# Pair interactions of 32 embeddings: another schedule for the former tile's layers, the first rows and the gathers

### What is the reference?

```python
e = jnp.stack([tbl_0[ids[:, 0]], ..., tbl_31[ids[:, 31]]], axis=1)   # 512 x 32 x 64
p, q = e[:, rows, :], e[:, cols, :]                                  # 496 pairs
pij = jnp.einsum('bpe,dpe,bpd->bp', p, kernel, q)                    # 512 x 496
z = pij @ W.T + b                                                    # 256
h = jnp.concatenate([z, dense_ctx], axis=1)                          # 272
h = jnp.maximum(h @ W_top1 + b_top1, 0.0)                            # 512
h = jnp.maximum(h @ W_top2 + b_top2, 0.0)                            # 256
y = h @ W_top3                                                       # 1
```

### What was edited?

Three tables of the schedule change. The parts of the former tile's layers, which were put at units 5 to 31 of the next tile, are put at units 9 to 36, and the 512-wide stage is cut into eight parts instead of four. In tile 0 the rows of a duo are turned up to three units before the first unit that needs them, where it was one unit for duos 8 and up and none for the others; the later tiles' rows jobs move by up to two units. In tile 2 POOL issues 11 gathers before its first adds, where it was 14. The instructions and their sizes stay the same.

```diff
-EARLY_GATHERS, GATHERS_EACH = (32, 32, 14, 0), (0, 0, 3, 0)
+EARLY_GATHERS, GATHERS_EACH = (32, 32, 11, 0), (0, 0, 3, 0)
...
-AHEAD_FROM = 8
-ROWS_AT = {7: 2, 14: 3, 28: 0, 34: 1}
-NEXT_TILE_FROM = 28
-TAIL_PARTS = {5: (0, 0, 4), 9: (1, 0, 2), 10: (1, 2, 4), 11: (1, 4, 6), 12: (1, 6, 8), 16: (2, 0, 3), 17: (2, 3, 6),
-              18: (2, 6, 9), 19: (2, 9, 12), 23: (3, 0, 2), 24: (3, 2, 4), 25: (3, 4, 6), 26: (3, 6, 8), 31: (4, 0, 2)}
+AHEAD = (0, 0, 0, 0, 0, 1, 1, 1, 1, 2, 3, 3, 3, 3, 3, 3)
+ROWS_AT = {5: 2, 16: 3, 27: 0, 34: 1}
+NEXT_TILE_FROM = 27
+TAIL_PARTS = {9: (0, 0, 4), 11: (1, 0, 2), 12: (1, 2, 4), 13: (1, 4, 6), 14: (1, 6, 8),
+              18: (2, 0, 2), 19: (2, 2, 3), 20: (2, 3, 5), 21: (2, 5, 6), 22: (2, 6, 8), 23: (2, 8, 9), 24: (2, 9, 11),
+              25: (2, 11, 12), 29: (3, 0, 2), 30: (3, 2, 4), 31: (3, 4, 6), 32: (3, 6, 8), 36: (4, 0, 2)}
...
-            at = max(0, first_unit(max(1, group * per)) - (group * per >= AHEAD_FROM))
+            at = max(0, first_unit(max(1, group * per)) - AHEAD[group * per])
```

### Where does the old version spend its time?

How to read it: one execution, slowest core, us unless ns; L and a number is a source line. 1 busy time by engine, 2 the same in 40 slices (tenths; PEclk the granted TensorE clock), 3 DMA queues, 4 the chain that set the end, 5 groups by cost and what they waited for, 6 DMA issues and landing times.

```text
span 254.6 us, 4955 instructions
## 1 busy us (share of the span) xinstructions
PE 203.3 (80%) x952; PEld 100.3 (39%) x952; DVE 206.4 (81%) x250; ACT 205.6 (81%) x1826; POOL 185.6 (73%) x218
## 2 busy tenths in 40 slices
PE   0378867968677999997977999967775999999766
PEld 0224322333233455442343555423232546553355
DVE  0135989998999998999998978789986877899941
ACT  2016798898899999999989998997779388589951
POOL 5777777777777777777887788888893675599900
PEclk9999979788999999999979999999996899999988
DMA  4456999512111111111001100000000000000000
GB/s 103 129 170 212 311 329 341 128 43 49 43 42 26 30 26 27 27 33 26 10 3 28 27 21 15 17 18 17 20 11 3 4 0 1 0 3 1 0 3 0
DMA packets 10271, 14.61 MB, mean 57 GB/s; under 512 B 4209, under 2 KB 5601, under 8 KB 10242
## 3 DMA queue, kind: packets, MB, share of 16 engines
q1 hardware_dynamic: 6146, 10.10, 12.4%
q0 software_dynamic: 4096, 4.20, 7.0%
HBM read 14.28 MB, written 0.00 MB: 56 GB/s over the span
## 4 chain that ended last, share of the span: by engine, by line
POOL 58%; issue 16%; PE 12%; ACT 10%; DVE 2%; DMA 1%; DVEq 0%
POOL emb L397 48%; POOL product L409 11%; ACT product L628 8%; PE t_ps L499 5%; PE t_ps L541 1%; DVE product L587 1%; PE job_ps L460 1%; PE job_ps L453 1%; DMA ids_sb<-ids 1%; PE job_ps L464 1%; PE job_ps L439 1%; ACT product L631 0%; DVE pij L574 0%; PE act_ps L550 0%; PE job_ps L550 0%
## 5 line engine op out<-in xcount | busy, mean ns | idle before, releaser
L628 ACT ACTIVATE product<-product 128x64 f32<-128x64 f32 x812 | 174.6, 432 | 13.1 <-DVE product L587 13.1
L587 DVE TENSOR_TENSOR product<-t_ps,emb 128x1024 f32<-128x1024 f32 (+4 forms) x156 | 155.1, 1022 | 32.8 <-PE t_ps L499 18.6
L499 PE MATMUL t_ps<-k_sb,emb_t 64*128 64x512 f32 (+5 forms) x624 | 149.9, 585 | 24.9 <-DVE product L587 13.3
L628 ACT ACTIVATION_READ_ACCUMULATOR product<-product 128x1 f32 x812 | 167.6, 346 | 0.0
L397 POOL DMA_INDIRECT emb<-tbl,ids_sb x128 | 121.0, 945 | 38.9 <-issue 36.6
L499 PEld LDWEIGHTS t_ps<-k_sb,emb_t 64*128 64x128 f32 x624 | 57.1, 200 | 80.0 <-issue 57.8
L409 POOL TENSOR_TENSOR product<-product 128x256 f32<-128x256 f32 (+5 forms) x84 | 63.9, 767 | 17.0 <-DVE product L587 12.5
L574 DVE TENSOR_REDUCE pij<-product 128x16 f32<-128x128 f32 (+5 forms) x86 | 61.6, 723 | 6.3 <-POOL product L409 6.3
L617 ACT COPY emb_t<-job_ps 128x128 f32<-128x128 f32 (+1 forms) x28 | 14.1, 505 | 22.4 <-PE job_ps L434 22.3
L434 PE MATMUL job_ps<-ident,emb 128*128 128x128 f32 x64 | 14.9, 329 | 14.6 <-DMA emb<-tbl,ids_sb 11.2
L631 ACT ACTIVATE product<-product 128x64 f32<-128x64 f32 x60 | 26.0, 442 | 0.1
(11 more groups left out here) (42 smaller groups left out, 50.4 us busy)
## 6 DMA issues: line engine op xcount, KB each, us to landing
emb<-tbl,ids_sb POOLq DMA_INDIRECT x128, 2.4
k_sb<-k_cols SPq DMA_DIRECT2D x2, 496.0 KB, 7.8
k_sb<-k_cols SPq DMA_DIRECT2D x2, 464.0 KB, 6.3
k_sb<-k_cols SPq DMA_DIRECT2D x2, 432.0 KB, 4.0
k_sb<-k_cols SPq DMA_DIRECT2D x2, 400.0 KB, 6.4
k_sb<-k_cols SPq DMA_DIRECT2D x2, 368.0 KB, 5.4
k_sb<-k_cols SPq DMA_DIRECT2D x2, 336.0 KB, 3.4
k_sb<-k_cols SPq DMA_DIRECT2D x1, 608.0 KB, 5.5
```

Of the source, the lines that this page charges most:

```text
L499: done = pe.matmul(t_ps[g % T_BUFFERS][:, half, 0:width], rows[own, m, :], k_sb[own, at:at + width], start=True, stop=True)
L587: done = dve.tensor_tensor(product[g % PRODUCT_BUFFERS][:, 0:2 * width].rearrange("p (h x) -> p h x", h=2), t_ps[g % T_BUFFERS][:, :, 0:wi ...
L628: done = act.activation(terms, terms, ACT.Copy, accum_out=act_ps[:, at:at + 1])
```

### How fast was the old version?

| | before |
|---|---|
| time, median of 3 runs | 256.95 us (255.94 to 257.03) |
| time of the profiled execution | 256.46 us |
| its span in the profile | 254.6 us |
| PE busy | 203.3 us (80%) |
| DVE busy | 206.4 us (81%) |
| ACT busy | 205.6 us (81%) |
| POOL busy | 185.6 us (73%) |

### What was expected?

GpSimd's gapless gathers and adds bound the first 193 us, PE tile 3 after unit 9. PE's 3.05 us plus about 0.4 us, less 0.5 us at the end: 256.95 - 3.0 = 254.0 us, range 251.5 to 256.9.

### Did it help?

The kernel needs nearly the same time, 0.47% less.

The changed kernel took 255.32 us (median of 20 runs, 254.11 to 257.30), the kernel before, run beside it, 256.79 us (20 runs, 255.52 to 258.28). The ratio is 0.9953 with a 95% interval of 0.9932 to 0.9973, so about 1.2 us were won (0.47% of 256.8); the two medians lie 1.5 us apart. The profiled execution of the changed kernel took 254.95 us, that of before 256.46 us.

What follows compares the result with a forecast made beforehand.

Steps and rivals of the forecast that it cites:

- within 0.5%: Whole kernel: the outcome that the time changes by no more than 0.5% either way, chance 0.24.
- PE is the limit of tile 3: Tile 3 after unit 9: PE busy 9.56 and 10.00 of 10 us, while DVE loses 1.46 and 2.57 us.
- the term of 3.05 us: Tile 3, unit 5: PE's 3.05 us wait for the former tile's sums goes, as units 5 to 8 run in it.
- 3.05 + 0.4 us won behind them: Behind the first 193 us: PE can win its 3.05 us wait plus small waits of about 0.4 us.
- So the first 193 us stay: Up to 193.34 us: GpSimd's gathers and adds run without a gap at unchanged pace, so nearly nothing is won.
- the three early gathers don't matter to the end: Tile 2: three fewer early gathers bring GpSimd's adds about 3.7 us forward, but unit 37 still ends where it did.
- The 0.5 us taken off for the end: Kernel's end: 0.5 us less gain, as DVE is nearly full (14.06 of 15 us) and ACT receives copies later.
- The feared causes: Kernel's end: DVE nearly full (14.06 of 15 us) and ACT receiving copies later, together 0.5 us.
- The way to be slower that was named: Three tiles: PE waits behind ACT's sums between first two stages; units 29 to 36 delay the end; about 258.5 us, slower 0.09.
- ACT loses more than DVE from 200 to 220 us: Tile 3 after unit 9: DVE loses 1.46 and 2.57 us in two 10 us windows, and ACT more.

### Why was the prediction right in its direction and wrong in its size?

The forecast was a gain of 3.0 us, from 256.95 to 254.0 us; measured were 256.79 and 255.32 us, a ratio of 0.9953 (0.9932 to 0.9973), or 1.2 us. The time lies in the range of 251.5 to 256.9 us, but the gain is less than half of what was said, and by the ratio it falls into the case "within 0.5%", which had a chance of 0.24.

**The main cause of the 1.2 us is the moved and thinner parts of the former tile's layers.** Put into the old kernel with 11 early gathers, and with tile 0 untouched, they gave 0.9952 (0.9920 to 0.9983), the whole gain. Turning ahead alone gave 1.0038 (1.0003 to 1.0074). The traces say where it is won: from the sum of tile 2's unit 35, the last one for which DVE waits for POOL, to the last transpose it took 49.7 to 50.6 us in the profiled executions with the moved parts, and 53.5 us in the kernel before. DVE's work in that stretch is the same (46.0 to 46.3 us), but its waits for PE were 3.2 to 3.8 us instead of 7.0 us. So the limit that the change moved is DVE waiting for PE; that PE is the limit of tile 3, as the prediction had it, holds to that extent. No run separates the later places from the thinner cut.

**The step that failed in its mechanism was the term of 3.05 us.** The prediction said that the 3.05 us in which PE stood before unit 5 for the former tile's sums would be filled by units 5 to 8. It had itself said that POOL's row of gathers and adds wouldn't end earlier, but didn't carry that on to DVE: at unit 1 of tile 3 DVE must take the sum of unit 35, whose adds POOL ends only near 191 us. In the changed kernel DVE stands there 4.11 us in one piece (its wait there was 0.64 us before), and PE, which has three buffers, stands 4.33 us behind it. Counted from that sum, PE starts again after 1.43 us instead of 3.03 us: 1.6 us were won of 3.05. With POOL's sums taken eight units behind and not five, the wait vanished, PE started at 190.46 us instead of 193.28 us, and DVE ended its sums 2.48 us earlier. That confirms the holder; the time came only to 0.9939 (0.9901 to 0.9978), because PE then stood 2.25 us at the end, until one of the later sums, and went on at the half clock.

**In the sum, the shortfall lies elsewhere.** The prediction put nothing down for the first 193 us, 3.05 + 0.4 us won behind them and 0.5 us lost at the end. The two profiled executions differ by 1.02 us lost up to the sum of unit 35, 3.56 us won from it to the last transpose, and 1.11 us lost behind that. So the middle came out in size in this pair, but by DVE's shorter waits (3.8 us), of which PE's earlier start is 1.6 us at most, and what is missing of the 3.0 us are the 1.02 us at the start and 0.6 us more at the end. The middle isn't a fixed price, though. In the kernel with turning ahead alone PE kept the full clock behind the same wait and the stretch took 51.07 us, against which the moved parts win only 0.5 to 1.3 us. How the 1.2 us of the medians divides is therefore not shown: the moved parts with 11 gathers in the old kernel, where the sum of unit 35 came only 0.10 us late, won no more than the whole change.

**"So the first 193 us stay" failed, as POOL's row can be delayed.** That the row of gathers holds them, and can't come earlier, was right: even when DVE was 2 us ahead in tile 0, POOL began tile 3's gathers at 132.74 us (132.42 before). But in the changed kernel PE stood 3.00 us before unit 27 of tile 0, at the job that turns tile 1's first rows, for gathers of tile 1. DVE turned a lead of 2.0 us into an arrears of 1.1 us, POOL began at 133.44 us, the sum of unit 35 came 1.02 us late, and POOL's adds of unit 37, which were to end where they did, ended at 194.37 us and not at 193.34 us. With only that job put three units later the ratio was 0.9921 (0.9894 to 0.9948). With all of tile 0 placed as before it was 0.9946 (0.9912 to 0.9980) and POOL began 0.70 us late all the same, while in two runs with the moved parts and the old places of all rows jobs but one it began 0.16 and 0.33 us late: so the new places of the rows jobs in tile 1 cost time of their own, which the lead would have covered in part. How the 1.02 us divides between the two isn't settled: the intervals overlap, and each time is that of one execution (in three with the changed order up to there POOL began at 133.44, 133.19 and 133.34 us).

**That the three early gathers don't matter to the end was right in the whole change.** With 14 again the changed kernel took 0.9937 (0.9906 to 0.9967), unit 35's sum came at 191.76 us instead of 191.85 us, and POOL's last adds of tile 2 ended at 194.30 us instead of 194.37 us. They do decide where DVE waits: with the moved parts and the old tile 0, 14 gathers made one wait of 3.09 us at unit 14 of tile 2, PE ran at the half clock after it, and the ratio was 0.9979 (0.9946 to 1.0012).

**The 0.5 us taken off for the end was short.** The stretch from the last transpose to the last copy was 1.11 us longer in the profiled execution (9.54 for 8.43 us). 1.07 us of that lie in two groups of the same matmuls, which took 1.22 for 0.71 us and 3.75 for 3.19 us: the granted clock fell to 0.50 (1.2 GHz) at about 242 us in the one execution, nearly 5 us earlier than in the other, where it was 1.00 up to 246 us. The feared causes, ACT's later copies and a fuller DVE, aren't what cost it. It isn't a fixed price of the change either: the changed kernel with 14 gathers took 8.19 us there. Filling PE's last pause with repeated matmuls left the 9.5 us as they were, so what sets the moment of the fall stays open.

**The way to be slower that was named** did show in part: PE stood 2.40 us in tile 2 and 1.08 us in tile 1 for ACT's copy between the first two stages, not at all in tile 3. It didn't outweigh the gain. The prediction also read that ACT loses more than DVE from 200 to 220 us: that holds for the first half (3.34 for 1.46 us), not for the second (1.68 for 2.57 us), and the sum didn't use it.

### What carries over to other kernels?

When a wait on one engine is to be filled, ask which engine must take what the filled time makes, and when that one is next held: here PE had three buffers, and the engine behind it waited for a fixed row of gathers and adds, so only 1.6 of the 3.05 us were to be had. Price such a change by the waits of the engine that is nearly full (DVE's for PE, 7.0 to 3.2 us), not by those of the engine that is moved. A resource that is busy without a gap can't be made earlier by speeding up its customers, but it can be made later, so moves ahead of it should be judged first by whether they can delay it. A job that is moved earlier in the order of one engine carries its own input with it: look up when that input lands, and if it is paced by something fixed, move the job only as far as that allows.

### What did the runs show of the hardware that was not expected?

The same wait of PE can end at either clock. In the kernel before and in the one with only tile 0's rows turned further ahead, PE stood 3.05 and 3.04 us at the same job of tile 3, with the same order of work around it. These are the windows around it, first the kernel before, then the other:

```profile
190.00:194.00 4.00, 0.95 (x5) 0.47 (x6) 3.36 (x7) 3.94 (x39) 3.11 (x5) 0.78 0.02 4
194.00:200.00 6.00, 6.00 (x24) 3.33 (x24) 2.93 (x5) 4.06 (x30) 1.97 (x3) 0.58 0.01 4
```

```profile
190.00:194.00 4.00, 1.31 (x8) 0.43 (x6) 3.36 (x6) 3.94 (x39) 3.58 (x5) 1.00 0.00 0
194.00:200.00 6.00, 5.61 (x32) 3.04 (x32) 5.01 (x9) 4.54 (x36) 2.75 (x4) 1.00 0.03 7
```

In the first the granted clock fell to 0.58 on the mean of 194 to 200 us, in the second it stayed at 1.00, and DVE got 2.93 and 5.01 us of work done in those six. The stretch from the sum of unit 35 to the last transpose differs by 2.4 us (53.47 and 51.07). A second pair shows the same: with 11 and with 14 early gathers PE stood 2.40 us at the same job of tile 2, and from 144 to 150 us the clock was 1.00 in the one and 0.73 in the other. Single runs of the kernel before spread from 255.52 to 258.28 us, as wide as what was looked for, so a difference between two profiled executions of this kernel has to be compared with that before a cause is read from it. With the moved parts the low clock cost less there: at 0.67 from 193 to 200 us DVE was busy throughout.
